# Routing a second expert stage in four parts, with the seconds placed from the top of each expert's slots

### What is the reference?

```python
# x: (8, 512, 128) float32, E = 8, K = 2, H = 512
def ffn(x, wg, w1, b1, w2, b2):
    xt = x.reshape(N, M); logits = xt @ wg
    scores = softmax(logits); topv, topi = top_k(scores, K)
    topv = topv / sum(topv, axis=-1, keepdims=True)
    masks = one_hot(topi.T, E)
    flat = masks.reshape(K * N, E)                 # all firsts, then all seconds
    locs = cumsum(flat, axis=0) - 1
    pos = sum(locs * flat, axis=-1).reshape(K, N).T
    valid = pos < capacity
    gate = topv * valid
    disp = zeros((E, capacity, M)).at[topi, where(valid, pos, 0)].add(xt[:, None, :] * valid[..., None])
    h = relu(einsum('ecm,emh->ech', disp, w1) + b1[:, None, :])
    y = einsum('ech,ehm->ecm', h, w2) + b2[:, None, :]
    return sum(gate[..., None] * y[topi, pos_c], axis=1)
def attention(x, ...):                             # per batch of 512 tokens and per head
    q = elu(x @ Wq.T + bq) + 1; k = elu(x @ Wk.T + bk) + 1; v = x @ Wv.T + bv
    kv = einsum('bthd,bthe->bhde', k, v)
    num = einsum('bthd,bhde->bthe', q, kv); denom = einsum('bthd,bhd->bth', q, k.sum(axis=1))
    return (num / clip(denom, 1e-6)) @ Wo.T + bo
x = x + 0.5 * ffn(layernorm(x)); x = x + attention(layernorm(x)); x = x + 0.5 * ffn(layernorm(x))
```

### What was edited?

The second routing has four parts of two batches each. In every expert, firsts are placed upward from the first slot, and seconds downward from the last slot, in the order of the tokens. The seconds of batches 0 and 1 are therefore placed with part 0, without the count of all firsts, and are stored right behind its firsts; the stores of the later parts' firsts wait until they have landed, as a later first may overwrite one of them where an expert is full. The seconds of parts 1 to 3 are placed in part 3; only there is the count of all firsts needed, to leave out those beyond the capacity. A row now carries one gate column and one target column for each expert (136 values where it had 130), so that it is marked once for both stores. Counts over earlier parts come from a running scan on VectorE (`before`) in place of a scan over sums that TensorE made. The gathers of the attention have four buffers for two, and a batch's gathers wait for the use of the batch four earlier, not of the one before it.

```diff
-PARTS = ((0, NG // 2, NG), (0, NG - 5, NG - 2, NG))
+PARTS = ((0, NG // 2, NG), (0, 2, 4, 6, NG))
+PT = GT * 2
-XW = C + K
+XW = C + 2 * E
@@ top2_steps (f == 1)
+                start = self.pick[:, part, :, :, 0]
+                if part == 0:
+                    ch.add(dve.memset(start, 0.0))
+                else:
+                    ch.add(dve.tensor_copy(start, self.before[:, part - 1, :, :, PT]))
...
+                    dve.tensor_tensor_scan(flat(self.before), run_on[:].rearrange("p g j -> p (g j)"), flat(self.pick), 0.0, ALU.mult, ALU.add).then_inc(picked, 1)
@@ counts, on TensorE, for early_counts and late_counts
+            def placed_seconds(part):
+                return {0: slice(0, 1), 3: slice(1, 4)}.get(part, slice(0, 0))
...
+                nc.tensor.matmul(firsts, tri[:], bits(own, 0), start=True, stop=False)
+                last = nc.tensor.matmul(firsts, ones_bf[:], above(own, 0), start=False, stop=True)
+                if n:
+                    nc.tensor.matmul(seconds, tri[:], bits(late, 1), start=True, stop=False)
+                    nc.tensor.matmul(seconds, ones_bf[:], above(late, 1), start=False, stop=True)
+                    nc.tensor.matmul(full, tri[:], bits(late, 1), start=True, stop=False)
+                    nc.tensor.matmul(full, ones_bf[:], above(late, 1), start=False, stop=False)
...
@@ place_steps
-                ch.add(dve.tensor_tensor_scan(cum[:, 1:], all_of[:, 0:E * n - 1], mask[:].rearrange("p e j -> p (e j)")[:, 1:], 0.0, ALU.add, ALU.mult))
+                ch.add(dve.scalar_tensor_tensor(by_expert(prod[:, 0:1])[:, 0], ps[:, 0], -1.0, self.pick[:, part, 0, :, 1:], ALU.add, ALU.mult))
+                if n:
+                    for q in range(n):
+                        for g in (1 + q, 1 + n + q):
+                            ch.add(dve.scalar_tensor_tensor(by_expert(prod[:, g:g + 1])[:, 0], ps[:, g], -1.0, self.pick[:, late.start + q, 1, :, 1:], ALU.add, ALU.mult))
...
@@ mark_steps
+                dve.scalar_tensor_tensor(columns(E, E - 1), bits(1, E - 1), 1.0 * N, of_tile(token_row[:, 0, ts], E - 1), ALU.mult, ALU.add).then_inc(row_marked, 1)
...
+                dve.scalar_tensor_tensor(columns(0, E), self.share[:], 0.5, of_tile(gap[:, ts], E), ALU.mult, ALU.mult).then_inc(row_marked, 1)
@@ dispatch
-                for part in range(3):
-                    gp.wait_ge(rows_placed, part + 1)
-                    gp.wait_ge(first_marked, 2 * part + 2)
...
-                gp.wait_ge(rows_placed, 4)
-                for part in range(3):
-                    gp.wait_ge(second_marked, 2 * part + 2)
...
+                def firsts(part):
+                    gp.wait_ge(firsts_placed, part + 1)
+                    gp.wait_ge(row_marked, 2 * part + 2)
+                    send(part, 0, firsts_in)
+
+                gp.wait_ge(last_marked, 1)
+                firsts(0)
+                gp.wait_ge(seconds_placed, 1)
+                send(0, 1, seconds_in)
+                gp.wait_ge(seconds_in[0], 16 * PT)
+                for part in range(1, 4):
+                    firsts(part)
+                gp.wait_ge(seconds_placed, 2)
+                for part in range(1, 4):
+                    send(part, 1, seconds_in)
@@ Gather
-        YB = 2
+        YB = 4
...
-                    if n >= 1:
-                        gp.wait_ge(yg_used[k], n)
+                    if n >= YB:
+                        gp.wait_ge(yg_used[k], n - YB + 1)
@@ Attention.tensor, in step s
-                    if s == NG - 1:
-                        self.route.early_counts(pe, 0)
...
+                    if s in (5, 7):
+                        self.route.counts(pe, (s - 5) // 2)
@@ Attention.vector, in step s
+                others_at = {4: row_scalar_steps(ch, dve, 0, PT), 5: route.top2_steps(dve, ch, 0),
+                             6: row_scalar_steps(ch, dve, PT, 2 * PT), 7: route.top2_steps(dve, ch, 1)}
...
+                    if s in (5, 7):
+                        finish(route.place_steps(dve, ch, (s - 5) // 2))
+                        finish(route.mark_steps(dve, ch, (s - 5) // 2))
```

More of the change, by code:

```diff
@@ L131, in macaron @@
         token_id = sb("token_id", [P, NT])
-        token_row = sb("token_row", [P, K, NT])
+        token_row = sb("token_row", [P, 2, NT])
         carry = sb("carry", [P, E, K * NT])
-        carry_early = [sb(f"carry_early{p}", [P, E, GT * PARTS[1][p + 1]]) for p in range(3)]
+        run_on = sb("run_on", [P, K * E, 1 + PT], BF16)
+        row_base = sb("row_base", [P, K, E])
         head_mask = sb("head_mask", [P, HEADS])
@@ L208, in macaron @@
         exp_gap = sem("exp_gap")
[L209 to L215, removed]
+        picked = sem("picked")
+        firsts_placed = sem("firsts_placed")
+        seconds_placed = sem("seconds_placed")
+        row_marked = sem("row_marked")
+        last_marked = sem("last_marked")
+        firsts_in = sems("firsts_in", 5)
+        seconds_in = sems("seconds_in", 5)
         counts_done = sem("counts_done")
@@ L367, in __init__ @@
                     self.raw = new("raw", [P, NT, E])
-                    self.pos = new("pos", [P, K * NT, E])
-                    self.cum = new("cum", [P, E, K * NT])
-                    self.place = new("place", [P, K * NT], I32)
+                    self.pick = new("pick", [P, 4, K, E, 1 + PT], BF16)
+                    self.before = new("before", [P, 4, K, E, 1 + PT], BF16)
+                    self.prod = new("prod", [P, 7, PT, E])
+                    self.rank = new("rank", [P, 7, PT])
+                    self.first_row = new("first_row", [P, 4, PT])
+                    self.row = new("row", [P, 4, PT])
+                    self.outside = new("outside", [P, 4, PT])
+                    self.share = new("share", [P, E, PT])
+                    self.place = new("place", [P, K, NT], I32)
             def open(self, stage):
@@ L538, in top2_steps @@
                 bt = lambda a: a.unsqueeze(2).to_broadcast([P, n, E])
-                oh = [self.choice[:, k * NT + ts.start:k * NT + ts.stop] for k in range(K)]
                 if f == 1:
+                    oh = [self.pick[:, part, k, :, 1:].rearrange("p e j -> p j e") for k in range(K)]
+                    start = self.pick[:, part, :, :, 0]
[3 more added lines that the diff above has]
+                        ch.add(dve.tensor_copy(start, self.before[:, part - 1, :, :, PT]))
                     dve.wait_ge(raw_ready, end)
@@ L543, in top2_steps @@
                 else:
+                    oh = [self.choice[:, k * NT + ts.start:k * NT + ts.stop] for k in range(K)]
                     dve.wait_ge(logits_done, end)
@@ L566, in top2_steps @@
                     if k == 0:
[L567 to L575, removed]
+                        ch.add(dve.tensor_tensor(oh[k], w, bt(top), ALU.is_equal))
+                        done = ch.n
+                        yield
+                        ch.wait(done)
                         ch.add(dve.scalar_tensor_tensor(L, oh[0], FAR, logits, ALU.mult, ALU.add))
@@ L579, in top2_steps @@
                         ch.wait(done)
-                    elif last_part:
+                    elif f == 0 and last_part:
                         dve.tensor_tensor(oh[k], w, bt(top), ALU.is_equal).then_inc(choice_done, 1)
@@ L583, in top2_steps @@
                         ch.add(dve.tensor_tensor(oh[k], w, bt(top), ALU.is_equal))
+                if f == 1:
+                    done = ch.n
+                    yield
+                    ch.wait(done)
+                    flat = lambda a: a[:, part].rearrange("p k e j -> p (k e j)")
+                    dve.tensor_tensor_scan(flat(self.before), run_on[:].rearrange("p g j -> p (g j)"), flat(self.pick), 0.0, ALU.mult, ALU.add).then_inc(picked, 1)
+                    yield
             def vector_first(self, dve, ch):
@@ L648, in tiles_of @@
                 return slice(GT * PARTS[self.f][part], GT * PARTS[self.f][part + 1])
[L650 to L663, removed]
@@ new lines, in placed_seconds, with count_bank @@
+            @staticmethod
+            def placed_seconds(part):
+                return {0: slice(0, 1), 3: slice(1, 4)}.get(part, slice(0, 0))
+            def count_bank(self, part):
+                late = self.placed_seconds(part)
+                groups = 1 + 2 * (late.stop - late.start)
+                if part == 3:
+                    return bank[4][:, 0:groups * PT * E].rearrange("p (g e j) -> p g e j", e=E, j=PT)
+                return psum[:, 4:6].rearrange("p b (t c) -> p (b t) c", t=2)[:, 0:groups, C + HEADS:C + HEADS + PT * E].rearrange("p g (e j) -> p g e j", j=PT)
@@ new lines, in counts @@
+            def counts(self, pe, part):
+                pe.wait_ge(picked, part + 1)
+                late = self.placed_seconds(part)
+                n = late.stop - late.start
+                to = self.count_bank(part)
+                bits = lambda qs, k: self.pick[:, qs, k, :, 1:]
+                above = lambda qs, k: self.before[:, qs, k, :, 0:PT]
```

(107 more changed lines are left out.)

114 lines of the change are left out of this document (34 added, 80 removed).

### What does the profiler show before the change?

One profiled execution on the slowest core, in us unless ns is written; L12 is line 12 of the kernel. 1 busy time (PEld: TensorE's weight loads), 2 busy tenths in 40 slices (PEclk: granted clock), 3 DMA queues, 4 the chain that ended last, 5 costly groups with the idle time before them and its releaser, 6 DMA issues.

```text
span 538.8 us, 5939 instructions
## 1 busy us (share of the span) xinstructions
PE 356.4 (66%) x1695; PEld 286.8 (53%) x1695; DVE 347.4 (64%) x1061; ACT 235.2 (44%) x430; POOL 266.8 (50%) x303
## 2 busy tenths in 40 slices
PE   7815597999998022886787685000268999999700
PEld 7803465888887012675666573000256888888500
DVE  6797466988886144677768656300017999999674
ACT  3685344776665022444437534000016666666300
POOL 8001765655620574565550627777700666666740
PEclk9999997999999656778776955555579999999955
DMA  8900216576653221111110101111140223321289
GB/s 246 369 32 5 54 40 195 156 220 209 200 178 111 75 55 34 40 40 40 40 40 1 38 23 46 49 54 49 54 125 0 75 84 81 95 67 40 91 314 292
DMA packets 43632, 53.32 MB, mean 99 GB/s; under 512 B 6646, under 2 KB 27152, under 8 KB 43600
## 3 DMA queue, kind: packets, MB, share of 16 engines
q1 hardware_dynamic: 30720, 33.69, 19.0%
q0 software_dynamic: 8512, 17.15, 11.5%
q10 hardware_dynamic: 4368, 2.10, 1.3%
HBM read 25.52 MB, written 27.39 MB: 98 GB/s over the span
## 4 chain that ended last, share of the span: by engine, by line
PE 28%; issue 10%; POOL 9%; another core or an unknown queue 5%; ACT 5%; DVE 5%; DMA 3%; POOLq 0%; DVEq 0%; SPq 0%; ACTq 0%
POOL xs_dram L771 5%; POOL yt_dram L901 3%; PE psum L941 3%; PE psum L937 3%; PE psum L938 2%; PE psum L953 2%; PE psum L954 2%; PE psum L952 2%; PE psum L1227 2%; PE psum L1207 2%; DMA ring<-yt_dram 2%; PE psum L971 2%; POOL xs_dram L765 1%; PE psum L925 1%
## 5 line engine op out<-in xcount | busy, mean ns | idle before, releaser
L1004 ACT ACTIVATE hf<-psum,bcol 128x512 f32<-128x512 f32 x128 | 88.3, 692 | 71.8 <-PE psum L941 59.1
L911 POOL DMA_INDIRECT xg<-xn_dram,gidx x64 | 63.8, 997 | 76.1 <-POOLq L1586 38.9
L901 POOL DMA_INDIRECT yt_dram<-y_sb,target x64 | 68.8, 1075 | 59.1 <-DVE y_sb L1056 41.5
L1041 DVE TENSOR_TENSOR hl<-hf,hh 128x512 fp32r<-128x512 f32 x128 | 88.8, 704 | 9.3 <-ACT hh L1006 6.3
L1145 POOL DMA_INDIRECT yg<-y_dram,slot x64 | 60.9, 952 | 65.9 <-DMA y_dram<-y_sb 27.3
L1030 DVE TENSOR_TENSOR xl<-psum,xh 128x512 fp32r<-128x512 f32 x32 | 21.9, 683 | 60.4 <-ACT xh L989 60.4
L937 PE MATMUL psum<-xh,wres 128*128 128x512 f32 x128 | 55.5, 434 | 4.5 <-ACT xh L989 4.5
L952 PE MATMUL psum<-hh,wres 128*128 128x512 f32 x128 | 53.4, 417 | 0.0
L941 PE MATMUL psum<-xl,wres 128*128 128x512 f32 x128 | 52.4, 410 | 0.3 <-issue 0.2
L938 PE MATMUL psum<-xh,wres 128*128 128x512 f32 x128 | 52.2, 408 | 0.0
L989 ACT CAST xh<-psum 128x512 fp32r<-128x512 f32 x32 | 18.9, 589 | 75.6 <-PE psum L925 69.1
(11 more groups left out here) (221 smaller groups left out, 763.1 us busy)
## 6 DMA issues: line engine op xcount, KB each, us to landing
yt_dram<-zeros SPq DMA_DIRECT2D x24, 256.0 KB
ring<-yt_dram SPq DMA_DIRECT2D x24, 256.0 KB
xs_dram<-zeros SPq DMA_DIRECT2D x16, 260.0 KB
xg<-xs_dram SPq DMA_DIRECT2D x16, 260.0 KB
wexp_raw<-in_L_ffn_w SPq DMA_DIRECT2D x16, 256.0 KB, 6.0
y_dram<-y_sb SPq DMA_DIRECT2D x16, 256.0 KB
x_sb<-in_L_attn_x SPq DMA_DIRECT2D x8, 256.0 KB, 4.0
xn_dram<-xns SPq DMA_DIRECT2D x8, 256.0 KB, 5.9
```

Of the source, the lines that this page charges most:

```text
L901: gp.indirect_dma_start(out=yt_dram, out_offset=bass.IndirectOffsetOnAxis(ap=target[:, j:j + 1], axis=0), in_=self.y_sb[:, s % YG, t], in_ ...
L911: gp.indirect_dma_start(out=self.xg[:, s % 4, t], out_offset=None, in_=xn_dram, in_offset=bass.IndirectOffsetOnAxis(ap=gidx[:, j:j + 1], a ...
L1004: one = nc.scalar.activation(self.hf[:, c], bank[1 + c][:], ACT.Relu, bias=bcol[:, at:at + 1])
L1041: dve.tensor_tensor(self.hl[:, s % 2, c], self.hf[:, c], self.hh[:, s % 2, c].bitcast(F32), ALU.subtract).then_inc(hl_ready[c], 1)
```

### How fast was the old version?

| | before |
|---|---|
| median time | 538.22 us (533.24 to 543.32) |
| the profiled execution's own time | 540.55 us |
| its span | 538.8 us |
| mean granted TensorE clock | 0.821 of full speed |
| busy: TensorE, VectorE, ScalarE, GpSimd | 356.4, 347.4, 235.2, 266.8 us |
| chain that ended last, largest single line | GpSimd, the stores of the seconds (L771), 5% of the span |
| all data moved | 53.32 MB, 99 GB/s over the span |

### What was expected?

The prediction took GpSimd's queue of indirect stores to set the end. 10.2 us less in that tail, with 4 us given back to added work, made a net gain of 6, perhaps 7 us: 531 us expected, range 518 to 543 us.

### What happened to the run time?

The edit cost 5.5% of the run time.

The kernel after the change takes 567.17 us (median of 10, 564.01 to 569.5) where the kernel before takes 538.04 us (10 runs): ratio 1.0546, 95% interval 1.0508 to 1.0583. It is about 29 us slower.

A forecast was written before the change was run, and what follows sets the result against it.

The forecast's parts named there:

- The tail of stores: Behind the last placement on GpSimd: 32 stores at 1.27 us each stay, 40.7 us where 50.9 us stood, 10.2 us less.
- Earlier gathers: Attention: four buffers remove waits for the rows' use; gathers end near 259 us, not 279 us, a gain off the path.
- Part 0 placed near 277 us: First routing part: placed near 277 us, its stores landing by 300 us, before part 1 is ready.
- Its 16 stores fill idle time for free: Part 0's moved stores on GpSimd: about 20.4 us, to fit idle stretches of 20.11 and 9.95 us before routing parts.
- The added work of ranking, placing and marking: VectorE's extra scan, groups and marked columns: about 2 us in the last part, about 2 us more reaching it.
- the sum of 6 to 7 us: Whole kernel: net gain, 10.2 us less in the store tail minus 4 us given back, 6 us, perhaps 7.
- The way to the other side: Five attention steps stretched 3 us each: last placement 15 us later, kernel 547 us; chance of slower by over 2% 0.11.

### Why was the prediction wrong?

The main cause: the change lets GpSimd issue 56 gathers in one unbroken run, and beside such a run what TensorE and VectorE have finished, by the records, reaches the waiting engine up to 19 us late. That holds the attention steps still between about 201 and 256 us. With four buffers and their looser wait added alone to the kernel before, it took 568.66 us beside 537.66 us; with the old wait put back alone in the kernel after, it took 538.0 us beside the same 537.66 us. The looser wait explains the whole of the loss; the four buffers with the old wait cost nothing.

The prediction said 531 us (518 to 543); its own terms, 10.2 us less and 4 us more, give 532 us. Term by term:

- The tail of stores: 8 of 40 stores leave it, 10.2 us less. This was right: 39.5 us from the first to the last start, where it was 49.7 us.
- Earlier gathers end near 259 us and their gain is "not on the path". This is the step that failed. Off the path for what they deliver, they were on it for what they do to their neighbours. The last gather came at 272 us, not 259 us, since batch 7's own wait for used rows hung on the steps that the gathers held up. The sum had no term for it; it should have had about 32 us (the last part is placed 42.4 us later after the change, and 10.8 us later with pauses between the gathers).
- Part 0 placed near 277 us. It was 309.4 us after the change, but 278.2 us once the gathers had a pause after each 8. The prediction gave no working for 277 us, so that it came so near is in part luck.
- Its 16 stores fill idle time for free. They did not, for the same reason: unbroken, they held up the attention step beside them. Letting the 8 firsts land before the 8 seconds go moved the last part from 350.80 to 343.04 us.
- The added work of ranking, placing and marking reaches the last part with 4 us. With both runs broken up, the last part was placed 3.0 us later than before, or 4.8 us counted from the first gather. That fits the 4 us, but no run isolates them: the same kernel has shorter runs of DMAs than the kernel before, and so gains at the same place. It took 528.0 us, ratio 0.9663 to the kernel before on its chip (548.15 us there; 537.66 us on another): the new routing does gain, once no long run is in its way, but this doesn't confirm the sum of 6 to 7 us.
- The way to the other side was named, with its mechanism, but as 3 us in each of five steps, 15 us in all and 547 us. That took the 3.55 us idle of VectorE, measured beside runs of 8 gathers, for the price beside a run of 56. The trace of before had the better row. There the first 24 gathers are unbroken (179.49 to 209.3 us), and TensorE is busy for only 2.72 of the 13 us from 203 to 216 us; the next stretch, beside a run of 8, has 10.82 of 13 (the number behind the length of the stretch is TensorE's busy time, then come weight loads, VectorE, ScalarE and GpSimd):

```profile
203.00:216.00 13.00, 2.72 (x12) 2.03 (x11) 5.39 (x27) 3.35 (x7) 4.99 (x7) 0.60 0.12 30
216.00:229.00 13.00, 10.82 (x50) 9.32 (x51) 8.17 (x35) 5.94 (x12) 7.61 (x9) 0.76 0.16 41
```

Part of that difference is that the attention only fills up there. With a pause after each 8 gathers TensorE was busy for 8.47 us from 203 to 216 us, and the mask of the key sums came at 207.97 us instead of 214.11 us (the gathers began 0.9 us earlier). So by estimate the 24 unbroken gathers hold the kernel before up by some 5 us at that place, more than the 3 us that the prediction took for a step, and 56 could be expected to cost more. The stalls also could be seen to go where GpSimd was idle: no wait of TensorE, VectorE or ScalarE is longer than 3.1 us between 281 and 299 us.

Two things stay open. The second expert stage is 5.6 us shorter after the change (3.8 us of it between the last store and the first turned rows); no run isolated that. And what carries the signals late inside the chip isn't shown: the runs show which pattern of issue does it, not the path.

### What carries over to other kernels?

Before an engine's DMA queue is freed to run ahead, look at what its neighbours do beside its longest unbroken run, in the rows that exist already; a wait that looks like lost time may be what lets the others move. Here a break of about 2 us after each 8 indirect DMAs removed most of the stall, with a wait for landing or with other work in it, and a break of 2.3 to 2.6 us after each 16 did not help. The price is most of the running ahead: with a wait for landing after each 8 the last gather started at 272.25 us, where the kernel before had 278.20 us and 64 gathers in one run would by estimate have started the last near 257 us. By the estimate in the next section what counts is whether the breaks leave 1.40 us for each DMA, and not the length of the run alone. When engines wait for work that the records call finished, and all of them at once, search for a common disturber rather than for a longer chain.

### What did the runs show of the hardware that was not expected?

- Beside an unbroken run of indirect DMAs from GpSimd, 1.25 us apart, VectorE and ScalarE went on 17.0 and 18.9 us after the end that the profile gives for TensorE's matmuls, and a chain on VectorE often took 1.4 us for a step instead of 0.2 us, at 52 GB/s and a DMA share of 0.21. The other way it was at once in the same stretch (VectorE's mask operations end at 229.58 us, TensorE goes on at 229.64 us), but not always: with the four buffers alone VectorE's keys are done at 210.89 us and TensorE takes them up at 213.64 us. The Trainium skill (SBUF — State Buffer, "SBUF: two separate sides") says that a DMA cannot be slowed by a compute operation "and vice versa". For the operations themselves the trace agrees: VectorE's small ones still take 0.16 us each. What comes late is the start of the next one, and that cost 31 us of the kernel, in 568.66 against 537.66 us. Which part of the path is at fault, the runs don't tell.
- The disturbance outlives the run: 8.3 us behind the last of 56 gathers, the last 5.8 us of it without any DMA at work.
- When it ends can be worked out, as an estimate from the rows: in the two kernels with 56 unbroken gathers the waits end 78.1 and 78.0 us after the first gather starts, which is 1.40 us for each, though one is issued every 1.25 us. The same 1.40 us fits the other runs, as if a backlog grew while they go on:

| DMAs in the run | kernel | first starts | 1.40 us for each | a long wait ends |
|---|---|---|---|---|
| 8 gathers | before | 241.79 us | 252.99 us | 253.19 us |
| 12 stores | before | 299.25 us | 316.05 us | 316.32 us |
| 16 stores | other work after each 8 gathers | 282.38 us | 304.78 us | 305.09 us |
| 4 gathers and 16 stores | after, with the old wait | 275.45 us | 303.45 us | 303.76 us |
| 64 gathers, a pause after each 16 | after, with that pause | 176.62 us | 266.22 us | 266.96 us |

By this the 3.55 us idle of VectorE in the kernel before, at 253.19 us, is the same thing at a small size. It also gives the condition for a break: it must let 1.40 us go by for each DMA, which a break of about 2 us does for 8 (11.2 us of about 12) and not for 16 (22.4 us of 22.0 to 22.3). It isn't exact: beside several runs of 8 stores the wait ended 1.1 to 1.3 us sooner. No run varied the length of the break, so whether a longer one after each 16 is enough isn't shown.
- It isn't in proportion to GpSimd's load. Runs of 8 with 2.0 to 2.6 us between them left TensorE 45.39 us of work in 60 us, an unbroken run 13.50 us, with 40 and 39 instructions of GpSimd.
- The wait for landing behind a batch of gathers was 1.99 to 2.6 us. The Trainium skill (DMA: Bandwidth & Descriptors, "Anatomy of one DMA — SWDGE (gpsimd) path") gives about 2.0 us as the fixed cost of such a DMA; by that, these pauses roughly agree.
- TensorE's granted clock fell with its work: 0.50, the lower level of 1.2 GHz, from 214 to 239 us, where it did 3.4 us of work in 25 us. That wasn't a cause of its own: its busy time over the whole kernel is 354.0 us after and 356.4 us before.
